# Gated cross-attention block: integer scales on all partitions, scaled rows on VectorE, gated products shared with GpSimd

### Which function is being tuned?

```python
def act_qdq(x):                         # 16 bits, one scale for the whole tensor
    qmax = 2.0 ** 15 - 1.0
    scale = jnp.maximum(jnp.max(jnp.abs(x)) / qmax, 1e-12)
    return jnp.clip(jnp.round(x / scale), -qmax - 1.0, qmax) * scale

x = x + tanh(g_xattn[0]) * attention(layernorm(x), ctx, ctx, Wq, Wk, Wv, Wo)
h = act_qdq(layernorm(x))
up = act_qdq(h @ lpbq_dequant(w_up).T)        # 2048 x 768; weights 4 bits in blocks of 32
gate = act_qdq(h @ lpbq_dequant(w_gate).T)
sig = fixed_qdq_u16(sigmoid(gate))
gate = act_qdq(gate * sig)
o = act_qdq(gate * up)
x = x + tanh(g_ffn[0]) * (o @ lpbq_dequant(w_down).T)
```

### What does the change do?

The scale is computed on all partitions: TensorE multiplies `part`, broadcast along the free dimension, with the identity, so that the row of maxima appears on every partition, and four small steps on VectorE follow in place of six and a second multiplication. `unit_q` holds the unit divided by `QMAX` beforehand. Rows 4 to 15 of the prologue go from GpSimd to VectorE. Of the six gated products VectorE makes tiles 0, 2 and 4, in halves, reading from PSUM what ScalarE rounded into it; GpSimd makes tiles 1, 3 and 5. VectorE rounds tile 0 in two halves, of which the second comes last. TensorE does `AWAKE` multiplications into an unused bank around the last scale, and the output is stored in five pieces.

```diff
-ACT_ROUNDS = [0, 1, 3, 4]
+ACT_ROUNDS = [1, 2, 3, 4]
+POOL_PRODUCTS = [1, 3, 5]
+DVE_PRODUCTS = [0, 2, 4]
+AWAKE = (3, 2)
...
@@ sync
-            for c in range(4):
-                sp.wait_ge(dn_free, 4 * c + 4)
-                sp.dma_start(out_v[:, 4 * c:4 * c + 4, :], xacc[:, 4 * c:4 * c + 4, :]).then_inc(y_out, 16)
+            stored = [0, 4, 8, 12, 15, TOK]
+            for j0, j1 in zip(stored, stored[1:]):
+                sp.wait_ge(dn_free, j1)
+                sp.dma_start(out_v[:, j0:j1, :], xacc[:, j0:j1, :]).then_inc(y_out, 16)
...
@@ gpsimd
-            pool.wait_ge(rs_ready, 2)
-            for j in range(4, TOK):
-                nc.gpsimd.tensor_scalar(xn[:, j, :], xacc[:, j, :], mv[:, j, 0:1], rs[:, j:j + 1],
-                                        ALU.subtract, ALU.mult).then_inc(xn_ready, 1)
...
+            for k, it in enumerate(POOL_PRODUCTS):
+                pool.wait_ge(u_rnd, k + 1)
+                nc.gpsimd.tensor_scalar(up[:, it, :], up[:, it, :], -ROUND, 1.0, ALU.add, ALU.mult).then_inc(u_int, 1)
+            for k, it in enumerate(POOL_PRODUCTS):
+                g = gate[:, it, :]
+                pool.wait_ge(u_int, k + 1)
+                if k < 2:
+                    pool.wait_ge(gs_rnd, k + 1)
+                    nc.gpsimd.tensor_scalar(g, g, -ROUND, 1.0, ALU.add, ALU.mult).then_inc(gs_whole, 1)
+                    pool.wait_ge(gs_whole, k + 1)
+                else:
+                    pool.wait_ge(gs_last, 1)
+                nc.gpsimd.tensor_tensor(g, up[:, it, :], g, ALU.mult).then_inc(o_made_pool, 1)
@@ scalar
-            for it in range(FT):
+            def round_up_psum(k):
+                it = DVE_PRODUCTS[k]
+                for h in range(2):
+                    if k:
+                        act.wait_ge(o_half, 2 * (k - 1) + h + 1)
+                    nc.scalar.activation(sc[h][:, :], up[:, it, h * 2 * CHUNK:(h + 1) * 2 * CHUNK], ACT.Copy,
+                                         bias=ROUND, scale=scb[:, UP, 1:2]).then_inc(u_psum, 1)
+            def round_gs(k):
+                g = gate[:, POOL_PRODUCTS[k], :]
+                nc.scalar.activation(g, g, ACT.Copy, bias=ROUND, scale=scb[:, GS, 1:2]).then_inc(gs_rnd, 1)
+            def int_gs(k):
+                if k >= 2:
+                    act.wait_ge(o_half, 2 * (k - 1))
+                nc.scalar.activation(int_b[k % 2], gate[:, DVE_PRODUCTS[k], :], ACT.Copy,
+                                     scale=scb[:, GS, 1:2]).then_inc(gs_int, 1)
+            round_up_psum(0)
+            for it in POOL_PRODUCTS:
                 nc.scalar.activation(up[:, it, :], up[:, it, :], ACT.Copy, bias=ROUND,
                                      scale=scb[:, UP, 1:2]).then_inc(u_rnd, 1)
             act.wait_ge(gm_ready, 4)
-            for it in range(1, FT):
-                ...
+            round_gs(0)
+            int_gs(1)
+            round_up_psum(1)
+            round_gs(1)
+            int_gs(2)
+            round_up_psum(2)
+            round_gs(2)
+            act.wait_ge(gs_rnd, 3)
+            g = gate[:, POOL_PRODUCTS[2], :]
+            nc.scalar.activation(g, g, ACT.Copy, bias=-ROUND).then_inc(gs_last, 1)
@@ vector
+            def scale_tokens(c):
+                for j in range(4 * c, 4 * c + 4):
+                    nc.vector.tensor_scalar(xn[:, j, :], xacc[:, j, :], mv[:, j, 0:1], rs[:, j:j + 1],
+                                            ALU.subtract, ALU.mult).then_inc(xn_ready, 1)
...
                 if n == 1:
                     dve.wait_ge(sd_ready, 2)
                     nc.vector.reciprocal(rs[:, 4:TOK], sd[:, 4:TOK]).then_inc(rs_ready, 1)
+                    dve.wait_ge(rs_ready, 2)
+                    scale_tokens(1)
+                if n in (5, 8):
+                    scale_tokens(2 + n // 8)
...
+            def global_scale(k, n):
                 dve.wait_ge(gm_row, k + 1)
+                nc.vector.tensor_reduce(big[:, n:n + 1], mb[:, 0:P], AX.X, ALU.max).then_inc(gm_step, 1)
+                dve.wait_ge(gm_step, 3 * k + 1)
                 dve.wait_ge(gm_unit, min(k, 2) if k < 4 else 3)
+                nc.vector.tensor_scalar(scb[:, n, 0:1], big[:, n:n + 1], unit_q[:, n:n + 1], TINY,
+                                        ALU.mult, ALU.max).then_inc(gm_step, 1)
+                dve.wait_ge(gm_step, 3 * k + 2)
+                nc.vector.reciprocal(inv[:, n:n + 1], scb[:, n, 0:1]).then_inc(gm_step, 1)
+                dve.wait_ge(gm_step, 3 * k + 3)
+                nc.vector.tensor_tensor(scb[:, n, 1:2], inv[:, n:n + 1], unit[:, n:n + 1], ALU.mult)\
+                  .then_inc(gm_ready, 1)
                 dve.wait_ge(gm_ready, k + 1)
...
+            def product_half(k, h):
+                cols = slice(h * 2 * CHUNK, (h + 1) * 2 * CHUNK)
+                dve.wait_ge(u_psum, 2 * k + h + 1)
+                if k:
+                    dve.wait_ge(gs_int, k)
+                nc.vector.scalar_tensor_tensor(out=gate[:, DVE_PRODUCTS[k], cols], in0=sc[h][:, :], scalar=ROUND,
+                                               in1=int_b[k % 2][:, cols], op0=ALU.subtract, op1=ALU.mult)\
+                  .then_inc(o_half, 1)
+            for k in range(3):
+                for h in range(2):
+                    product_half(k, h)
+                dve.wait_ge(o_half, 2 * k + 2)
+                lane_maxima(OUT, DVE_PRODUCTS[k], gate[:, DVE_PRODUCTS[k], :])
+                if k:
+                    dve.wait_ge(o_made_pool, k)
+                    lane_maxima(OUT, POOL_PRODUCTS[k - 1], gate[:, POOL_PRODUCTS[k - 1], :])
+            dve.wait_ge(o_made_pool, 3)
+            lane_maxima(OUT, POOL_PRODUCTS[2], gate[:, POOL_PRODUCTS[2], :])
...
+            halves = [gate[:, 0, h * 2 * CHUNK:(h + 1) * 2 * CHUNK] for h in range(2)]
+            round_here(halves[0], 1)
+            quantised(halves[0])
+            for it in range(1, FT):
                 if it in ACT_ROUNDS:
                     dve.wait_ge(o_rnd, ACT_ROUNDS.index(it) + 1)
                 else:
+                    round_here(gate[:, it, :], 2)
+                quantised(gate[:, it, :])
+            round_here(halves[1], 3)
+            quantised(halves[1])
@@ tensor
+            def spread(k, n):
                 pe.wait_ge(gm_part, k + 1)
-                for t in range(n, m):
-                    last = mm(mb[0:1, (t - n) * P:(t - n + 1) * P], part[:, t:t + 1], ident[:, :])
-                last.then_inc(gm_row, 1)
-                pe.wait_ge(gm_step, 5 * k + 5)
-                mm(mb[:, CHUNK:CHUNK + 2 * (m - n)], ones1[0:1, :],
-                   sc1[0:1, n:m, :].rearrange("a t c -> a (t c)")).then_inc(gm_bc, 1)
+                mm(mb[:, 0:P], part[:, n:n + 1].broadcast_to([P, P]), ident[:, :]).then_inc(gm_row, 1)
...
+            def stay_awake(count):
+                for _ in range(count):
+                    mm(ob[:, :], w_dn[:, 0, 0:P], w_dn[:, 0:2, :].rearrange("p a m -> p (a m)"))
             pe.wait_ge(fg_free, 8 * FT)
+            pe.wait_ge(wd_free, N_DN)
+            pe.wait_ge(lane_max, 4 * FT - 2)
+            stay_awake(AWAKE[0])
+            spread(4, OUT)
+            stay_awake(AWAKE[1])
             pe.wait_ge(gm_ready, 5)
```

More of the change, by code:

```diff
@@ L149, in gated_block @@
         epst = keep("epst", [P, 1])
-        ones1 = keep("ones1", [1, P])
         hi_x = keep("hi_x", [P, TOK])
@@ L156, in gated_block @@
         part = keep("part", [P, 5])
[L157 to L161, removed]
+        big = keep("big", [P, 5])
+        unit = keep("unit", [P, 5])
+        unit_q = keep("unit_q", [P, 5])
+        inv = keep("inv", [P, 5])
         scb = keep("scb", [P, 5, 2])
@@ L278, in gated_block @@
         lane_max = sem("lane_max")
-        gm_part, gm_row, gm_step, gm_bc, gm_ready = (
-            sem(f"gm_{n}") for n in ("part", "row", "step", "bc", "ready"))
+        gm_part, gm_row, gm_step, gm_ready = (sem(f"gm_{n}") for n in ("part", "row", "step", "ready"))
         gm_unit = sem("gm_unit")
@@ L286, in gated_block @@
         g_int, sg_ready, s_int, gs_ready = sem("g_int"), sem("sg_ready"), sem("s_int"), sem("gs_ready")
-        u_rnd, gs0_int, gs_int, o_made = sem("u_rnd"), sem("gs0_int"), sem("gs_int"), sem("o_made")
+        gs0_int, gs_int, gs_rnd = sem("gs0_int"), sem("gs_int"), sem("gs_rnd")
+        gs_whole, gs_last = sem("gs_whole"), sem("gs_last")
+        u_psum, u_rnd, u_int = sem("u_psum"), sem("u_rnd"), sem("u_int")
+        o_half, o_made_pool = sem("o_half"), sem("o_made_pool")
         o_rnd, o_rnd2, o_quant = sem("o_rnd"), sem("o_rnd2"), sem("o_quant")
@@ L421, in _ @@
                          w_down.rearrange("(o p) m -> p o m", p=P)).then_inc(wf_in[2], 16)
-            for c in range(4):
-                sp.wait_ge(dn_free, 4 * c + 4)
-                sp.dma_start(out_v[:, 4 * c:4 * c + 4, :], xacc[:, 4 * c:4 * c + 4, :]).then_inc(y_out, 16)
-            sp.wait_ge(y_out, 64)
+            stored = [0, 4, 8, 12, 15, TOK]
+            for j0, j1 in zip(stored, stored[1:]):
```

(86 more changed lines are left out.)

### Where does the old version spend its time?

One profiled execution on the slowest core, in us unless ns is written; L12 is line 12 of the kernel. 1 busy time (PEld: TensorE's weight loads), 2 busy tenths in 40 slices (PEclk: granted clock), 3 DMA queues, 4 the chain that ended last, 5 costly groups with the idle time before them and its releaser, 6 DMA issues.

```text
span 1405.6 us, 18130 instructions
## 1 busy us (share of the span) xinstructions
PE 1281.4 (91%) x7154; PEld 707.0 (50%) x7154; DVE 953.0 (68%) x1256; ACT 604.9 (43%) x740; POOL 971.9 (69%) x448
## 2 busy tenths in 40 slices
PE   5899999999999999999999999999998888699138
PEld 3555545554555455545554555455554334377137
DVE  4766667666766677667766676666767885668972
ACT  3344444444444444444444444444443334348730
POOL 5677787878787887788778877887787787302100
PEclk8899999999999999999999999999999999799669
DMA  4000000000000000000000000000001000000001
GB/s 122 9 5 1 1 12 5 1 1 5 12 1 1 2 16 1 1 1 16 1 1 1 16 1 1 1 16 1 1 1 46 4 1 1 23 1 0 0 0 60
DMA packets 24417, 13.69 MB, mean 10 GB/s; under 512 B 13962, under 2 KB 24076, under 8 KB 24332
## 3 DMA queue, kind: packets, MB, share of 16 engines
q1 hardware_dynamic: 24332, 12.53, 3.1%
HBM read 10.29 MB, written 2.10 MB: 9 GB/s over the span
## 4 chain that ended last, share of the span: by engine, by line
PE 62%; DVE 31%; issue 2%; ACT 2%; POOL 1%; SPq 1%; DMA 0%; DVEq 0%; POOLq 0%
PE scores L1070 19%; PE desk L1070 16%; PE ob L1070 15%; DVE mx L750 12%; PE mb L1070 11%; DVE desk L800 8%; DVE o_sb L803 3%; DVE lanes L933 1%; DVE xacc L784 1%; ACT up L709 1%; DVE gate L1042 1%; DVE gate L1015 1%; PE desk L1152 1%; DMA w_q<-in_L_xattn_Wq 0%; DVE w_nat L827 0%
## 5 line engine op out<-in xcount | busy, mean ns | idle before, releaser
L463 POOL TENSOR_TENSOR psum_p<-psum_p,ring 128x1024 f32<-128x1024 f32 (+1 forms) x350 | 833.4, 2381 | 150.0 <-ACT ring L628 116.1
L750 DVE TENSOR_REDUCE mx<-mb 128x2 f32<-128x804 f32 (+1 forms) x502 | 498.3, 993 | 292.1 <-PE mb L1070 292.0
L628 ACT ACTIVATE ring<-scores 128x1024 f32<-128x1024 f32 (+1 forms) x416 | 403.9, 1022 | 388.6 <-PE scores L1070 388.6
L1070 PE MATMUL ob<-ring,v_pair 128*64 128x512 f32 (+1 forms) x1664 | 404.1, 604 | 0.3 <-ACT o_sb L639 0.3
L1070 PE MATMUL mb<-k_hi,q_hi 64*128 64x402 f32 (+1 forms) x1004 | 217.0, 428 | 33.2 <-DVE mx L750 24.3
L1070 PEld LDWEIGHTS mb<-k_hi,q_hi 64*128 64x128 f32 x1004 | 94.6, 184 | 258.2 <-DVE mx L750 164.3
L1070 PEld LDWEIGHTS ob<-ring,v_pair 128*64 128x64 f32 (+1 forms) x1664 | 102.9, 136 | 175.4 <-issue 142.6
L1070 PE MATMUL scores<-q_hi,d_hi 64*128 64x512 f32 (+1 forms) x832 | 166.1, 394 | 0.0
L1070 PE MATMUL scores<-q_hi,d_lo 64*128 64x512 f32 (+1 forms) x832 | 165.5, 392 | 0.0
L1070 PE MATMUL scores<-q_lo,d_hi 64*128 64x512 f32 (+1 forms) x832 | 165.4, 392 | 0.0
L459 POOL TENSOR_TENSOR psum_p<-ring 128x1024 f32<-128x1024 f32 x32 | 75.7, 2367 | 84.1 <-issue 71.1
(11 more groups left out here) (199 smaller groups left out, 1172.6 us busy)
## 6 DMA issues: line engine op xcount, KB each, us to landing
xacc<-in_x SPq DMA_DIRECT2D x4, 512.0 KB, 6.9
out<-xacc SPq DMA_DIRECT2D x4, 512.0 KB, 2.9
v_pair<-in_ctx SPq DMA_DIRECT2D x2, 768.0 KB
w_k<-in_L_xattn_Wk SPq DMA_DIRECT2D x16, 64.0 KB, 2.0
w_q<-in_L_xattn_Wq SPq DMA_DIRECT2D x16, 64.0 KB, 2.1
w_v<-in_L_xattn_Wv SPq DMA_DIRECT2D x16, 64.0 KB, 2.1
w_o<-in_L_xattn_Wo SPq DMA_DIRECT2D x8, 128.0 KB, 2.1
shift<-nmT SPq DMA_DIRECT2D x64, 2.0 KB
```

Of the source, the lines that this page charges most:

```text
L463: nc.gpsimd.tensor_tensor(acc, acc, ring[0:rows, i % RING, :], ALU.add).then_inc(added, 1)
L628: nc.scalar.activation(ring[0:rows, i % RING, :], sc[i % 2][0:rows, :], ACT.Exp, scale=SCALE)\
L750: nc.vector.tensor_reduce(mx[:, :, j, u], bank[:, :, 0:MPIECES[u][1]], AX.X, ALU.max)\
L1070: return nc.tensor.matmul(out_, lhsT, rhs, start=start, stop=stop, skip_group_check=onto)
```

### What were the times without the change?

| what | value |
|---|---|
| median of three runs | 1410.68 us |
| the profiled execution: time, span | 1407.57 us, 1405.6 us |
| PE, DVE, ACT, POOL busy in the span | 91%, 68%, 43%, 69% |
| twelve passes over the tensor for the product and its maxima, VectorE | 1324.34 to 1351.82 us |
| first eight down products, then each further eight | 1357.96 to 1363.72 us, then 3.46 us |
| last addition to `xacc` on the chain of waits | 1401.75 us, 0.48 us long |

### What was expected?

TensorE bounds the unchanged attention; before it the kernel waits for rows, behind it for chains of maxima and passes. Terms 2.5, 2, 5.4, 1.0, 1.9, 1.1, 0.6 sum to 14.5 us off 1410.7: 1396.2 us, range 1390.5 to 1402.5.

### Faster or slower?

Run time went down by 1.1%.

The changed kernel took 1394.64 us (median of four runs, 1393.23 to 1395.51) against 1410.35 us for the kernel before on the same chips: ratio 0.9886, 95% interval 0.9863 to 0.9908, so 15.7 us less. The forecast was 1396.2 us.

The account below looks back on a forecast made before the run.

Parts of the forecast that it names:

- Prologue: Before the attention: VectorE instead of GpSimd scales rows, first four ready at about 28.6 instead of 32.2 us; 2.5 us gained.
- Scales: Input, gate and up scales: multiplication back to all partitions, its copy and one small step go; 1.0 us off each.
- Last scale: Scale ahead of the down products: from lanes' maxima to broadcast values took 2.7 us; 1.0 us off.
- Products: Gated product stage: shared with GpSimd, whose chain ends near 1344, last maximum near 1346.4 us; 5.4 us, up scale included.
- First half tile: Behind the last scale: first quantised half comes about 1.4 us after it instead of 3.3; 1.9 us gained.
- Clock: Down products: added multiplications raise the clock, 0.50 as the last products began, at best in part; 1.1 of 2.3 us.
- Last store: End of the kernel: the smaller last store of the output gives 0.6 us.
- The way to slower: GpSimd's conversions at 9.7 us a tile: chain ends some 37 us later, 1433 us in all; slower had chance 0.03.

### Why the prediction came close: the forecast of 1396.2 us, point by point

The kernel went from 1410.35 to 1394.64 us, ratio 0.9886 (0.9863 to 0.9908). The main cause is the sharing of the six gated products between VectorE and GpSimd: it gave 4.8 of the 13.5 us between the two traces. With all six back on VectorE the kernel took 1402.13 us, and the stage from the up scale to the last whole-tensor maximum 36.2 us instead of 31.4. The next parts are the scales computed on all partitions (3.4 us in the traces; alone in the old kernel 1405.03 us), the higher clock at the first down products (2.1) and the earlier first half tile (1.7). The forecast, 14.5 us off 1410.7, was 1.6 us from the median, and that was in part luck: four of its terms were off by about half or more. The prologue and the last scale gave less than forecast, the clock and the last store more, and the errors cancelled.

- **Prologue, forecast 2.5 us, measured about 1.** This term was mis-sized. The step was that VectorE scales four rows in 1.38 us, has them at 28.6 us and gives back little. The groups took 2.26 and 2.41 us while GpSimd was working, the rows came at 29.4, and the transposes started 2.7 us sooner from their release instead of 3.6. By the first multiplication of the attention windows more than half of that was gone, VectorE being busy 9.1 of 10 us from 30 to 40 us. From the reciprocal that releases the rows to that multiplication it took 30.2 to 30.8 us in three traces with the rows on GpSimd and 28.6 to 30.8 in four with them on VectorE, 0.8 us apart on the mean; the start of the windows itself was 1.3 us earlier in the changed kernel than before.
- **Scales, forecast 1.0 us each.** In the old kernel with this part alone the input scale gave 0.7, the up scale 0.8 and the last 0.7, since the multiplication that fills all partitions takes 0.81 us against 0.60 for the old one, whose result went to one partition; the forecast had allowed nothing for that. The gate stage gave 1.8, where TensorE had stood still for 1.1 us between the scale's two multiplications.
- **Last scale in the full change, forecast 1.0 us, measured 0.2.** The forecast left out that three of the five added multiplications (those into the unused bank, which keep the clock up) stand ahead of the scale's own on TensorE. At the low clock they ran until 1344.7 us by the chain of waits, while the maxima were ready at 1343.7. Without them the way from the maxima to the first down product was 0.5 us shorter.
- **Products, forecast 5.4 us with the up scale, measured 5.5.** The size was right, the reason only half. The forecast let GpSimd's chain close the stage. It ended 0.3 us before VectorE could take the last maximum, so VectorE's passes closed it. The forecast also missed 3 us of waiting: VectorE's pass that makes the first tile's integers took 2.93 us instead of 1.29 and a one-column step 1.49 instead of 0.16 while GpSimd converted. When two of GpSimd's conversions were moved behind them, both became short, VectorE began 3 us sooner, and the stage ended no sooner (31.6 us against 31.4), because it then waited for GpSimd. So the missed wait cost next to nothing here: GpSimd's last product ended at 1340.94 us and one maximum of 2.29 us stands behind it, so with GpSimd's chain as it was the stage could have ended at most 0.3 us sooner.
- **First half tile, forecast 1.9 us, measured 1.7.** From the scale to the first down product 1.75 us instead of 3.41. This is read from the two traces; no run had it alone.
- **Clock, forecast 1.1 of 2.3 us, measured 2.1.** The first eight down products took 3.69 us at a granted clock of 1.00, against 5.76. Without the added multiplications they took 5.97 at 0.61.
- **Last store, forecast 0.6 us, measured 1.3.** The piece of 128 KB landed in 1.7 us, the pieces of 512 KB in 2.9. The forecast took half the size of this term. This too is read from the two traces alone.
- **The way to slower**, GpSimd converting at the prologue's 1.21 us for 256 elements, did not come: a full tile of 2048 took 1.90 us.

The attention, whose code is the same in all seven kernels, varies by more than most of these terms. From the windows' first multiplication to the last sum into `xacc` it took 1159.8 us before, 1160.5 after, and 1159.9 to 1165.5 in the five experiments. Its length goes with TensorE's granted clock from 1080 to 1150 us: 0.98 where it took 1159.8, 1159.9 and 1160.5 us, 0.95 at 1161.9, 0.90 at 1164.5, and 0.88 at 1165.4 and 1165.5. With the products back on VectorE, eight multiplications at 1099.4 us took 3.49 us that take 1.94 in the changed kernel, after 11 us in which TensorE had done the same in both. So parts under some 3 us are told from the traces' stretches and not from totals. Why the clock fell in some executions stays open. The three traces with 0.90 or less all have the prologue's rows on VectorE, but so has the changed kernel's with 0.98; whether moving the rows makes the fall likelier, and whether the prologue's 1 us reaches the end, was not shown. With the rows back on GpSimd the kernel took 1395.84 us, within the noise of 1394.64.

### What carries over to other kernels?

When a whole-tensor reduction closes a stage, count the passes of each engine between its two scales and share them until the chains end together; then shortening one chain alone gives nothing, as 3 us off VectorE's start did here. Try to give the engine that shares work with GpSimd one operand from PSUM (VectorE's products kept their speed that way here; no run had them read both from SBUF beside GpSimd), and check by the durations of the smallest instructions whether the two stand in each other's way. Multiplications that keep TensorE's clock up belong where no needed multiplication queues behind them.

### What did the runs show of the hardware?

- **VectorE and GpSimd stop each other, by instruction.** VectorE's one-column multiplication of two SBUF operands took 1.49 us beside GpSimd's conversions and 0.16 without; its conversion of 2048 columns to 16 bits 2.93 and 1.29 us; four row scalings 2.26 to 2.75 and 1.38. Its product of a PSUM operand and an SBUF operand took 2.34 to 2.36 us for two halves beside GpSimd, near the 2.29 us of a whole tile read from SBUF while GpSimd was idle. GpSimd's own conversion, started while VectorE's was running, took 2.53 us instead of 1.92. The Trainium skill, page "SBUF — State Buffer", section "SBUF: two separate sides", describes the port pair that both use as "an **exclusive lock**, not a bandwidth split", taken by VectorE in its two-port modes, or with two SBUF inputs when the GpSimd instruction reads SBUF. By that rule the PSUM operand keeps the products free, and the trace agrees: the 1.49 us step ended when GpSimd's second conversion did, near 1320.05 us, and the products were not held up.
- **The clock after a pause.** TensorE had been idle for 21.5 us when the added multiplications began; they ran at 0.50, and the stretch from 1344.4 us was granted 0.92, the one from 1347.8 us 1.00. Without them the eight first down products had 0.61, the next stretch 1.00.
- **The clock can fall in one execution and not in another on the same instructions.** From 1100 to 1110 us, inside the attention, TensorE was granted 0.66 or 0.67 in three of seven traces and 1.00 in four; eight multiplications there took 3.49 us in one trace and 1.94 in another.
- **A multiplication with a broadcast column** and 128 output partitions took 0.81 us on the chain at the low clock, the one-partition form 0.60.
